# Adding and turning two result rows per token with ordinary matmuls instead of a VectorE sum and transposes

## The chip, the core and the metric

The kernel runs on one core of one Trainium2 chip. The metric is the device time of one execution in microseconds (us). Three runs of the kernel before gave 939.94, 940.37 and 942.62 us; the median is 940.37 us.

## What is computed

The input `x` holds 16 images of 128 channels by 32 x 32 positions in float32. A channel attention block (layer norm, q/k/v, softmax over 32 x 32 channel pairs, output projection) is added to `x`. Then every one of the 16384 tokens goes through a mixture of experts: a gate picks two of eight experts, each expert is a 128 -> 512 -> 128 network with gelu, and the two results are weighted and added to the token. Cut to what matters here, with the last lines those that the change touches:

```
x = x + attention(_ln_c(x))
t = _to_tokens(x)                       # (image, token, channel)
xf = _ln_t(t)
top_w, top_i = top_k(xf @ Wg + bg, 2);  top_w = softmax(top_w)
out = sum over e of w_dense[:, e] * (gelu(xf @ W1[e] + b1[e]) @ W2[e] + b2[e])
x = _from_tokens(t + out, x)            # back to (image, channel, token)
```

## The kernel before, in words

The kernel is written with explicit semaphores; each engine runs its own list of instructions in program order. It has three stretches.

In the first (`phase1`), the 16 images go through attention, layer norm and gating in a software pipeline whose order is fixed by hand-written tables of places (`PLACE_0` to `PLACE_2`). Normalised token rows are scattered by GpSimd into a DRAM array `rows`, sorted by expert. Two of its TensorE steps serve below as a measure: `gram_mm` (L427) multiplies eight 128 x 128 float32 blocks of an image and accumulates them in PSUM, eight calls of `matmul` per image, and `x2_turn` (L487) turns eight blocks of an image by a matmul with `ident_wg` (the identity and eight more columns) as the moving operand, again eight calls of `matmul` per image.

In the second (`phase2`), pairs of 384-row tiles go through the experts. Each weighted result row of 128 floats is scattered by GpSimd to the DRAM array `outs`, which holds, for each token, its two result rows side by side.

The third (`phase3`) is the stretch that the change touches. It goes over the 16 images, `n` from 0 to 15, with `par = n % 2`:

- SyncE's queue (`load_z`, L381) loads the 1 MB of `outs` that belongs to image `n` into one of six buffers `z_all[n % 6]`, laid out as 128 partitions x 8 blocks (`SUBS`) x 2 results (`TOP`) x 128 channels. Load 6 and later wait until the buffer has been read (L391).
- VectorE adds the two results of every token, `z_add` (L1119), into `zsum[par]`, a view of the tile `f_tm`.
- TensorE turns the eight blocks of `zsum[par]` with eight transposes against the identity, `result_turn` (L580), into `pZ[par]`. These are two PSUM tensors of two banks each, `pT` for even images and `pX2` for odd ones. The transposes are recorded under L402, the line of the helper `turn_all`.
- VectorE adds `pZ[par]` to the image in SBUF, `result` (L1126). The 16 images were brought back from DRAM while the second stretch ran.
- ScalarE's queue stores the image, `store` (L764), 512 KB each.

VectorE's program order is `z_add(0), result(0), z_add(1), result(1), ...`, because `phase3` calls its pieces image by image. `result_turn(n)` also waits for `result(n - 2)`, which frees its PSUM tensor. A trace writes `pX` for the tile that the code calls `pX2`.

Of the kernel before, what the change touches and what calls it, by code (L numbers as in the profile page):

```python
# [27 lines left out]
ALU = mybir.AluOpType  # L28
# [4 lines left out]
IMAGES, C, TOKENS = 16, 128, 1024  # L33
# [5 lines left out]
E, HID, TOP = 8, 512, 2  # L39
BLOCKS = HID // P  # L40
SUBS = TOKENS // P
# [55 lines left out]
def build(nc, x, ln_gamma, ln_beta, W_qkv, temperature, W_out, b_out, Wg, bg, W1, b1, W2, b2, out, rows, outs, x2d):  # L97
    ctx = ExitStack()
    with ctx:
        def sb(name, shape, dt=F32):  # L100
            return ctx.enter_context(nc.sbuf_tensor(name, shape, dt))

        def sb2(name, shape, dt=F32):
            return [sb(f"{name}{i}", shape, dt) for i in range(2)]

        def sem(name):
            return ctx.enter_context(nc.semaphore(name))
# [17 lines left out]
        ident, ones, before, other_head = (sb(n, [P, P]) for n in ("ident", "ones", "before", "other_head"))  # L125
# [29 lines left out]
        f_tm = sb2("f_tm", [P, SUBS, ROW])  # L155
# [26 lines left out]
        z = sb2("z", [P, SUBS, TOP, C])  # L182
        z_all = z + [images[:, n:n + 2, :].rearrange("p n (s k c) -> p (n s) k c", k=TOP, c=C) for n in range(IMAGES, BUFFERS + E * W_IMAGES, 2)]
        image = lambda n: images[:, bass.ds(n, 1), :].rearrange("p n t -> p (n t)")
        zsum = [t[:, :, 0:C] for t in f_tm]

        stage = [t[:, :, :, :].rearrange("p s k c -> p (s k c)")[:, 0:2 * HID] for t in z]
        fill = z[1][:, :, :, :].rearrange("p s k c -> p (s k c)")[:, 0:2 * SUBT * ROW].rearrange("p (s r) -> p s r", r=ROW)
# [15 lines left out]
        pZ = [pT, pX2]  # L204
# [8 lines left out]
            fold_steps lg_ready top_steps dtop_ready etop_ready ranks_done gate_steps rows_ready send_due  # L213
            ident_copied table_steps table_ready fill_ready
            xg_turned xh_ready xl_ready up_done gelu_done hi_by_act hi_by_vec lo_done down_done y_out y_turned
            marks_copied mark_steps y_scaled orow_ready copied masked z_added z_turned result_ready""".split()
        S = {n: sem(n) for n in names}
        sem2 = lambda name: [sem(f"{name}{i}") for i in range(2)]
        x_loaded, xr_loaded, x2_stored, w_staged, xg_loaded, outs_sent = map(
# [1 line left out]
        z_loaded = [sem(f"z_loaded{i}") for i in range(len(z_all))]  # L221
# [9 lines left out]
        sub_of = lambda s: slice(s * P, (s + 1) * P)  # L231
# [12 lines left out]
        def phase1(engine, pieces, extra=()):  # L244

            order = [(place(name, n), fn, n) for n in range(IMAGES) for name, fn in pieces]
            order += [(at, fn, 0) for at, fn in extra]
            for _, fn, n in sorted(order, key=lambda piece: piece[0]):
                fn(n, n % 2)
# [24 lines left out]
        def phase3(engine, *pieces):  # L274

            for n in range(IMAGES):
                for piece in pieces:
                    piece(n, n % 2)
# [3 lines left out]
        def _(sp):  # L282
# [98 lines left out]
            def load_z(n):  # L381
                b = n % len(z_all)
                sp.dma_start(z_all[b][:, :, :, :].rearrange("p s k c -> p (s k c)"), outs_v[n]).then_inc(z_loaded[b], 16)
# [4 lines left out]
                sp.wait_ge(outs_sent[j], all_pairs * (16 * SUBT) + 16)  # L388
            for n in range(IMAGES):
                if n >= len(z_all):  # L390
                    sp.wait_ge(S["z_added"], n - len(z_all) + 3)  # L391
                load_z(n)
            for par in range(2):
                sp.wait_ge(result_stored[par], 16 * IMAGES // 2)
# [3 lines left out]
        def _(pe):  # L398
            def turn_all(dst, src, n, done):

                for s in range(n):
                    mm = pe.transpose(dst[:, sub_of(s)], src(s), ident[:, :])  # L402
                mm.then_inc(done, 1)
# [174 lines left out]


            def result_turn(n, par):  # L580
                pe.wait_ge(S["result_ready"], n + 1)
                pe.wait_ge(S["z_added"], n + 3)
                turn_all(pZ[par], lambda s: zsum[par][:, s, :], SUBS, S["z_turned"])

            pe.sem_inc(S["z_turned"], 2)
            phase3(pe, result_turn)


# [183 lines left out]
        def _(ve):  # L772
# [343 lines left out]
            phase2(ve, lasts, turn)  # L1116


            def z_add(n, par):  # L1119
                b = n % len(z_all)  # L1120
                ve.wait_ge(z_loaded[b], n // len(z_all) * 16 + 16)
                ve.wait_ge(S["z_turned"], n + 1)
                zk = z_all[b]
                ve.tensor_tensor(zsum[par], zk[:, :, 0, :], zk[:, :, 1, :], ALU.add).then_inc(S["z_added"], 1)  # L1124

            def result(n, par):  # L1126
                ve.wait_ge(S["z_turned"], n + 3)
                ve.tensor_tensor(image(n), pZ[par][:, :], image(n), ALU.add).then_inc(S["result_ready"], 1)

            ve.sem_inc(S["z_added"], 2)  # L1130
            ve.sem_inc(S["result_ready"], 2)
            ve.wait_ge(x2_back, 16 * IMAGES)
            phase3(ve, z_add, result)


        @block.gpsimd
# [75 lines left out]
```

## Time and profile before

| | |
|---|---|
| three runs, median | 940.37 us |
| the profiled execution, device time | 939.76 us |
| its span, first to last instruction | 938.0 us |
| granted TensorE clock, mean | 0.883 |
| TensorE matmul / VectorE / GpSimd / ScalarE busy | 77% / 70% / 59% / 57% |

The profiled execution's device time is 1.76 us longer than its span. A row of the timeline gives start, duration, engine, line, operation, `out<-in`, the number of merged instructions, and in brackets the idle time of the engine ahead of it and what ended it. PE is TensorE's matmul, PEld its weight load, DVE VectorE, SPq and ACTq the DMA-issuing queues of SyncE and ScalarE. The granted clock of TensorE is a share of 2.4 GHz: 1.00 is 2.4 GHz and 0.50 is 1.2 GHz. `x8` in a row counts the instructions that the chip recorded, which need not be the number of calls in the code.

### The profile page before, as it was taken

How to read it: one execution, taken by the hardware profiler on the slowest of the kernel's cores; microseconds unless marked ns; L12 is line 12 of the kernel's file. 1: busy time of each engine (PE TensorE's matmuls, PEld its weight loads, DVE VectorE, ACT ScalarE, POOL GpSimd, SP SyncE). 2: the span in 40 equal slices, each digit the busy share in tenths (PEclk: the TensorE clock that was granted, in tenths of full speed). 3: DMA queues.
4: the chain of work that ended last, by engine and by line, in shares of the span. 5: the costliest groups of instructions: out<-in, count | busy, mean ns of one | idle time of the engine just before them, and what ended most of it. 6: DMA issues, size and time to landing. Idle time of an engine off the chain costs nothing.

```text
span 938.0 us, 16820 instructions
## 1 busy us (share of the span) xinstructions
PE 720.5 (77%) x4193; PEld 661.2 (70%) x4193; DVE 658.4 (70%) x2132; ACT 534.7 (57%) x1195; POOL 557.4 (59%) x552
## 2 busy tenths in 40 slices
PE   5776757777677520299999999999999999993443
PEld 4665546555566410299999999999999999992332
DVE  3688888888878741177777787777777777772554
ACT  3556456565455410177777777777777777771000
POOL 1037777777777777356766666667666667674000
PEclk9889998999988765599999999999999999997555
DMA  5153635335333223222324252244325322524992
GB/s 193 39 179 101 210 120 167 120 123 183 105 120 119 95 75 124 64 65 80 121 84 160 76 162 85 84 153 123 129 80 198 86 80 77 172 66 172 416 401 113
DMA packets 53335, 124.78 MB, mean 133 GB/s; under 512 B 13081, under 2 KB 29250, under 8 KB 51234
## 3 DMA queue, kind: packets, MB, share of 16 engines
q1 hardware_dynamic: 29858, 77.09, 25.3%
q0 software_dynamic: 17088, 35.55, 11.0%
q10 hardware_dynamic: 6336, 11.54, 3.4%
q8 instruction: 20, 0.33, 0.1%
q14 instruction: 33, 0.27, 0.1%
HBM read 65.35 MB, written 58.79 MB: 132 GB/s over the span
## 4 chain that ended last, share of the span: by engine, by line
PE 56%; POOL 18%; DVE 10%; issue 10%; DMA 2%; ACT 2%; SPq 1%; POOLq 1%; DVEq 0%; ACTq 0%
POOL rows L1146 17%; PE pR L402 7%; PE pM L407 7%; PE pM L408 7%; PE pM L409 7%; PE pT L407 3%; PE pT L409 3%; PE pT L408 3%; PE pX L407 3%; PE pX L409 3%; PE pX L408 3%; PE pT L402 3%; DVE f_tm L1124 2%; PE pX L402 2%; DVE stats L781 2%
## 5 line engine op out<-in xcount | busy, mean ns | idle before, releaser
L1166 POOL DMA_INDIRECT outs<-y_tm,orow x276 | 305.8, 1108 | 164.2 <-DVE y_tm L1076 99.7
L1146 POOL DMA_INDIRECT rows<-f_tm,slot x256 | 247.7, 968 | 134.1 <-issue 78.7
L1048 DVE TENSOR_TENSOR hl<-t_cm,hh 128x768 fp32r<-128x768 f32 x184 | 176.8, 961 | 50.6 <-ACT hh L723 47.0
L407 PE MATMUL pM<-hh,weights 128*128 128x384 f32 x368 | 127.8, 347 | 0.0
L408 PE MATMUL pM<-hl,weights 128*128 128x384 f32 x368 | 123.9, 337 | 0.0
L409 PE MATMUL pM<-hh,weights 128*128 128x384 f32 x368 | 123.8, 336 | 0.0
L713 ACT ACTIVATE t_cm<-pT,cols 128x384 f32<-128x384 f32 x184 | 97.1, 579 | 38.3 <-PE pT L409 38.3
L713 ACT ACTIVATE t_cm<-pX,cols 128x384 f32<-128x384 f32 x184 | 97.1, 573 | 0.0
L723 ACT ACTIVATE hh<-t_cm 128x768 fp32r<-128x768 f32 x92 | 77.9, 847 | 30.2 <-PE pM L409 24.8
L1036 DVE TENSOR_TENSOR xl<-pR,xh 128x384 fp32r<-128x384 f32 x92 | 51.3, 557 | 50.6 <-ACT xh L704 49.6
L402 PE MATMUL pR<-ident,xg 128*128 128x128 f32 x276 | 47.0, 280 | 40.7 <-DMA xg<-rows 39.3
L704 ACT ACTIVATE xh<-pR 128x384 fp32r<-128x384 f32 x92 | 45.2, 492 | 46.3 <-PE pR L402 40.8
L728 ACT ACTIVATE y_cm<-pM,cols 128x384 f32<-128x384 f32 x92 | 53.6, 583 | 29.0 <-PE pM L409 29.0
L408 PEld LDWEIGHTS pM<-hl,weights 128*128 128x128 f32 x368 | 69.2, 188 | 0.0
L407 PEld LDWEIGHTS pM<-hh,weights 128*128 128x128 f32 x368 | 69.1, 188 | 0.0
L409 PEld LDWEIGHTS pM<-hh,weights 128*128 128x128 f32 x368 | 69.0, 188 | 0.0
L487 PE MATMUL pX<-ident_wg,images 128*128 128x136 f32 x192 | 39.0, 375 | 38.0 <-DVE images L878 37.9
L407 PE MATMUL pT<-xh,weights 128*128 128x384 f32 x184 | 66.4, 361 | 0.0
L402 PEld LDWEIGHTS pR<-ident,xg 128*128 128x128 f32 x276 | 31.6, 143 | 47.3 <-issue 45.6
L1076 DVE TENSOR_TENSOR y_tm<-pR,wrow 128x384 f32<-128x384 f32 x92 | 51.0, 555 | 18.5 <-PE pR L402 18.5
L487 PEld LDWEIGHTS pX<-ident_wg,images 128*128 128x128 f32 x192 | 34.3, 264 | 42.0 <-DVE images L878 42.0
L409 PE MATMUL pT<-xh,weights 128*128 128x384 f32 x184 | 62.4, 339 | 0.0
(186 smaller groups left out, 1637.2 us busy)
## 6 DMA issues: line engine op xcount, KB each, us to landing
xg<-rows SPq DMA_DIRECT2D x92, 198.0 KB
images<-in_x SPq DMA_DIRECT2D x32, 512.0 KB, 4.1
images<-outs SPq DMA_DIRECT2D x10, 1024.0 KB, 12.1
x2d<-images SPq DMA_DIRECT2D x16, 512.0 KB, 4.9
images<-x2d SPq DMA_DIRECT2D x16, 512.0 KB
out<-images ACTq DMA_DIRECT2D x16, 512.0 KB, 7.6
rows<-z SPq DMA_DIRECT2D x16, 396.0 KB, 3.4
z<-outs SPq DMA_DIRECT2D x6, 1024.0 KB, 10.1
```

The costliest lines, as they stand in the source:

```text
L402: mm = pe.transpose(dst[:, sub_of(s)], src(s), ident[:, :])
L407: pe.matmul(dst, ah, bh, start=start, stop=False)
L408: pe.matmul(dst, ah, bl, start=False, stop=False)
L409: return pe.matmul(dst, al, bh, start=False, stop=stop)
L487: mm = pe.matmul(x2_tm[par][s], x_res[par][:, sub_of(s)], ident_wg[:, :], start=True, stop=True)
L713: act.activation(h[half][:, tile_of(k)], pU[half * HALF + k], ACT.Gelu, bias=B1(e, half * HALF + k)).then_inc(S["gelu_done"], 1)
L723: act.activation(hh[half][:, :], h[half][:, 0:HALF * TILE], ACT.Copy).then_inc(S["hi_by_act"], 1)
L728: act.activation(y_cm[j][:, :], pD[j], ACT.Identity, bias=B2(e)).then_inc(S["y_out"], 1)
L1036: ve.tensor_tensor(xl[j][:, :], pX, xh[j][:, :].bitcast(F32), ALU.subtract).then_inc(S["xl_ready"], 1)
L1048: ve.tensor_tensor(hl[half][:, :], h[half][:, 0:HALF * TILE], hh[half][:, :].bitcast(F32), ALU.subtract)\
L1146: po.indirect_dma_start(rows[:, :], bass.IndirectOffsetOnAxis(ap=slot[par][:, k, s:s + 1], axis=0), f_tm[par][:, s, :], None).then_inc(row ...
L1166: po.indirect_dma_start(outs[:, :], bass.IndirectOffsetOnAxis(ap=orow[j][:, s:s + 1], axis=0), y_tm[j][:, s, :], None).then_inc(outs_sent[ ...
```

## The change

The VectorE sum `z_add`, its buffer `zsum` and its semaphore `z_added` are gone. TensorE now reads both result rows of a token straight from the loaded buffer: for each of the eight blocks it does two calls of `matmul` with the block as the stationary operand and the identity as the moving one, the first starting an accumulation in PSUM and the second adding to it. So the 8 transposes of an image become 16 calls of `matmul`. `result_turn` waits for the load itself, and loads 6 to 15 wait for `z_turned` (the turn of the buffer's last user is done) in place of `z_added`.

```diff
-        zsum = [t[:, :, 0:C] for t in f_tm]
...
                 if n >= len(z_all):
-                    sp.wait_ge(S["z_added"], n - len(z_all) + 3)
+                    sp.wait_ge(S["z_turned"], n - len(z_all) + 3)
                 load_z(n)
...
             def result_turn(n, par):
+                b = n % len(z_all)
+                pe.wait_ge(z_loaded[b], n // len(z_all) * 16 + 16)
                 pe.wait_ge(S["result_ready"], n + 1)
-                pe.wait_ge(S["z_added"], n + 3)
-                turn_all(pZ[par], lambda s: zsum[par][:, s, :], SUBS, S["z_turned"])
+                for s in range(SUBS):
+                    for k in range(TOP):
+                        mm = pe.matmul(pZ[par][:, sub_of(s)], z_all[b][:, s, k, :], ident[:, :], start=k == 0, stop=k == TOP - 1)
+                mm.then_inc(S["z_turned"], 1)
...
-            def z_add(n, par):
-                b = n % len(z_all)
-                ve.wait_ge(z_loaded[b], n // len(z_all) * 16 + 16)
-                ve.wait_ge(S["z_turned"], n + 1)
-                zk = z_all[b]
-                ve.tensor_tensor(zsum[par], zk[:, :, 0, :], zk[:, :, 1, :], ALU.add).then_inc(S["z_added"], 1)
-
             def result(n, par):
                 ve.wait_ge(S["z_turned"], n + 3)
                 ve.tensor_tensor(image(n), pZ[par][:, :], image(n), ALU.add).then_inc(S["result_ready"], 1)
 
-            ve.sem_inc(S["z_added"], 2)
             ve.sem_inc(S["result_ready"], 2)
             ve.wait_ge(x2_back, 16 * IMAGES)
-            phase3(ve, z_add, result)
+            phase3(ve, result)
```

## Rows read from the trace of the kernel before

**Rows 1.** The page: span, and the granted clock in 40 slices, in tenths.

```profile
span 938.0 us, 16820 instructions
...
PEclk9889998999988765599999999999999999997555
```

**Rows 2.** Timeline, 868.5 to 877.5 us (start, us, engine, line, operation, idle before).

```profile
872.11 1.22 DVE L1124 TENSOR_TENSOR f_tm<-images 128x1024 f32<-128x1024 f32 x1
...
873.47 1.94 PE L402 MATMUL pT<-ident,f_tm 128*128 128x128 f32 x8 [2.54 <-DVE f_tm L1124]
875.45 1.23 DVE L1128 TENSOR_TENSOR images<-pT,images 128x1024 f32<-128x1024 f32 x1 [2.12 <-PE pT L402]
876.59 1.22 DVE L1124 TENSOR_TENSOR f_tm<-images 128x1024 f32<-128x1024 f32 x1
```

**Rows 3.** Waits, 858 to 938 us (waiter, releaser, us in total, times, longest).

```profile
PE pX L402 <- DVE f_tm L1124: 20.3, 8, 2.5
DVE images L1128 <- PE pX L402: 17.0, 8, 2.1
```

**Rows 4.** Groups by line and shape, 858 to 938 us (count, busy us, mean ns).

```profile
L402 PE MATMUL pX<-ident,f_tm 128*128 128x128 f32 x64 | 15.5, 424 | 20.3 <-DVE f_tm L1124 20.3
L402 PE MATMUL pT<-ident,f_tm 128*128 128x128 f32 x64 | 15.5, 424 | 31.0 <-DVE f_tm L1124 31.0
...
L1128 DVE TENSOR_TENSOR images<-pT,images 128x1024 f32<-128x1024 f32 x8 | 9.8, 1225 | 17.0 <-PE pT L402 17.0
```

**Rows 5.** One line's instructions, L427 and L487 (count: ns least, median, most).

```profile
L427 PE MATMUL pM<-images x256: 274/275/582, 15.0 to 303.1; 128*128 128x128 f32 x128
...
L487 PE MATMUL pX<-ident_wg,images x192: 279/431/596, 39.7 to 335.7; 128*128 128x136 f32 x192
L487 PE MATMUL pR<-ident_wg,images x64: 279/431/434, 41.2 to 336.1; 128*128 128x136 f32 x64
```

**Rows 6.** Timeline of TensorE, two L427 bursts, from 281.3 and from 28.7 us.

```profile
281.47 1.95 PE L427 MATMUL pM<-images 128*128 128x128 f32 x16
...
28.80 3.61 PE L427 MATMUL pM<-images 128*128 128x128 f32 x16 [0.51 <-ACT images L593]
```

**Rows 7.** Stretches (length; busy PE, PEld, DVE, ACT, POOL; clock, DMA share, GB/s).

```profile
298.00:300.00 2.00, 2.00 (x11) 2.00 (x10) 0.15 (x1) 2.00 (x6) 1.41 (x2) 0.50 0.22 74
300.00:302.00 2.00, 2.00 (x13) 2.00 (x12) 1.68 (x8) 0.09 (x1) 1.47 (x2) 0.56 0.49 181
302.00:304.00 2.00, 2.00 (x21) 2.00 (x19) 1.72 (x11) 1.17 (x5) 1.61 (x2) 1.00 1.00 258
...
394.00:396.00 2.00, 2.00 (x8) 2.00 (x7) 0.63 (x2) 1.15 (x3) 0.00 (x0) 0.50 0.40 101
396.00:398.00 2.00, 2.00 (x11) 1.96 (x10) 0.69 (x1) 1.97 (x4) 0.00 (x0) 0.67 0.33 110
398.00:400.00 2.00, 2.00 (x13) 2.00 (x12) 1.93 (x6) 1.64 (x4) 0.00 (x0) 1.00 0.00 0
```

**Rows 8.** Stretches of the last part; columns as in Rows 7.

```profile
862.00:868.00 6.00, 1.94 (x8) 1.57 (x8) 2.74 (x3) 0.00 (x0) 0.00 (x0) 0.50 1.01 423
868.00:912.00 44.00, 19.39 (x80) 15.67 (x80) 22.77 (x20) 0.00 (x0) 0.00 (x0) 0.50 1.01 419
912.00:938.00 26.00, 9.70 (x40) 7.84 (x40) 12.29 (x11) 0.00 (x0) 0.00 (x0) 0.50 0.31 125
```

**Rows 9.** DMA queues, 858 to 938 us (packets, MB, share of 16 engines).

```profile
q1 hardware_dynamic: 2304, 16.78, 50.9%
q10 hardware_dynamic: 2304, 8.39, 25.7%
q8 instruction: 1, 0.02, 0.1%
```

**Rows 10.** Chain and timeline: first load, first sum, last turn, last result.

```profile
858.11 4.93 DMA z<-outs
...
863.13 1.23 DVE L1124 TENSOR_TENSOR f_tm<-z 128x1024 f32<-128x1024 f32 x1 [11.28 <-DMA z<-outs]
...
931.71 1.94 PE L402 MATMUL pX<-ident,f_tm 128*128 128x128 f32 x8 [2.54 <-DVE f_tm L1124]
933.68 1.22 DVE L1128 TENSOR_TENSOR images<-pX,images 128x1024 f32<-128x1024 f32 x1 [2.12 <-PE pX L402]
```

More of the change, by code:

```diff
@@ L215, in build @@
             xg_turned xh_ready xl_ready up_done gelu_done hi_by_act hi_by_vec lo_done down_done y_out y_turned
-            marks_copied mark_steps y_scaled orow_ready copied masked z_added z_turned result_ready""".split()
+            marks_copied mark_steps y_scaled orow_ready copied masked z_turned result_ready""".split()
         S = {n: sem(n) for n in names}
```

## The prediction

> **What bounds the kernel now.** I read the page first, for where the last stretch begins and at which clock it runs. The clock digit falls to 5 for the last four slices [rows 1], that is 1.2 GHz from about 855 us on. Then I read the timeline of one image in that stretch [rows 2]. It shows three things that take turns. The VectorE sum starts at 872.11 us. The eight transposes start 1.36 us later, at 873.47. The final add starts 1.98 us after that, at 875.45. The next sum starts 1.14 us later, at 876.59. Together that is 4.48 us per image. The waits say the same from the other side [rows 3]: TensorE waits 2.5 us for the sum, and VectorE waits 2.1 us for the transposes. So neither engine is full. VectorE's program order sum(n), result(n), sum(n+1) makes a closed circle of the three steps, and 4.48 us is its length.
>
> The circle runs from the first sum at 863.13 us to the last result, which starts at 933.68 [rows 10]. The DMA engines aren't the limit all the way: they are full up to 912 us, but at 31% after that [rows 8]. So the loads are ahead, and the end of the stretch belongs to the circle.
>
> **What the change removes.** Sixteen sums of about 1.22 us leave VectorE, and with them the circle: VectorE then holds only result(n), 1.225 us per image [rows 4]. TensorE can turn image n+1 while VectorE adds image n, since the two use different PSUM tensors. result(n-2), which must have freed the tensor, is done long before: it ends about 1.3 us after turn(n-2) does, and turn(n-1) lies between. So VectorE's 16 x 1.225 = 19.6 us hide under TensorE, except the last one. That cover would be gone only if a turn took less than a result.
>
> **What it adds on TensorE, counted in records.** This is the term that decides, and the count of calls in the code misleads here. The transposes of the last stretch are 16 images x 8 = 128 calls, and the profile has 64 + 64 = 128 records of them [rows 4], so one record per call. Ordinary float32 matmuls differ. `gram_mm` (L427) has 16 x 8 = 128 calls and 256 records, and `x2_turn` (L487) also has 128 calls and 192 + 64 = 256 records [rows 5]. So each ordinary float32 call is two weight loads and two matmuls, and the 16 new calls of an image are 32 records where there were 8.
>
> The price of a record comes from the accumulating bursts of L427, the same operation and size as the new one. At the full clock 16 records spread over 1.95 us, the last of which lasts 0.275 us: (1.95 - 0.275) / 15 = 0.1117 us from start to start [rows 5, 6]. At the half clock I take the transposes: 8 records in 1.94 us, of 0.424 us each, (1.94 - 0.424) / 7 = 0.217 us [rows 2, 4]. The L427 burst that ran almost wholly at the half clock agrees: (3.61 - 0.275) / 15 = 0.222 [rows 6]. So an image costs 32 x 0.1117 = 3.57 us at the full clock and 32 x 0.217 = 6.94 us at the half clock. Before, it was 4.48. The change gains at one clock and loses at the other.
>
> **Which clock.** TensorE will come to this stretch idle and at 0.50. From the first landing on it works without a break: the first turn lasts longer than the 2.5 us in which the next megabyte lands at 420 GB/s [rows 8]. The trace has such bursts. From 394 us TensorE is busy 2.00 of 2.00 us at 0.50, the clock is at 0.67 in the next 2 us, and it is at 1.00 from 398 on [rows 7]. From 298 it is also busy throughout, with these very matmuls (L487, then L427), at 0.50 and 0.56, and at 1.00 from 302 on [rows 7]. So I take 5 us at the half clock, with 3 and 7 as bounds, and then the full clock. Work at the half clock goes on at about half the speed, so 5 us of it cost 5 x (1 - 0.1117 / 0.217) = 2.4 us (bounds 1.5 and 3.4).
>
> **Moved waits.** TensorE now waits for the load itself. Behind this wait in its queue stand only later turns, and VectorE's results wait for those. SyncE's queue now releases load n after turn(n-6) and not after sum(n-6). The first release comes near 869 us, about 5 us later than before, and load 6 isn't wanted before the seventh turn, at 863.2 + 2.4 + 6 x 3.57 = 887. Of the first six loads (6.3 MB) some 2.6 MB are then still to move, so the queue doesn't run dry and the later release costs nothing. Without that stock each release would cost up to a load's latency, 4.93 us when nothing else moves [rows 10].
>
> **Are the DMA engines late next?** The stretch moves 16.78 + 8.39 = 25.17 MB [rows 9], which is 1.57 MB or 3.75 us per image at 420 GB/s, a little over TensorE's 3.57. But the loads start 5 us ahead of TensorE and have six buffers. From 860.5 us the total needs 25.17 / 0.42 = 59.9 us, to 920.4, while TensorE alone needs until about 923. So I put DMA waits at nothing, with 0 to 4 us as bounds; the upper end is one bare load's latency.
>
> **Code.** TensorE's instructions of the stretch grow from 256 to 1024 loads and matmuls. One 16 KB fetch on the instruction queue lies in the stretch now [rows 9]; some four would then be needed. Nothing in the trace shows a stall from it: between 302 and 304 us TensorE ran 21 matmuls and 19 weight loads in 2 us with the DMA engines full [rows 7], and the new rate is 64 per 3.57 us, slightly less. I take nothing, with 0 to 4 us as bounds.
>
> **The sum.** TensorE starts at 863.2 us, right after the first landing (the first sum started at 863.13 [rows 10]). It works 16 x 3.57 = 57.2 us, plus 2.4 for the slow start, plus 0.2 for the last record's drain: 923.0. Before, the last turn ended at 931.71 + 1.94 = 933.65 [rows 10] and the span at 938.0, 4.35 us later: a result, a store and its landing, unchanged. So the span becomes 923.0 + 4.35 = 927.4 us, 10.6 us less. Against the profiled execution's own 939.76 us that is 929.2. The median of the runs, 940.37, lies 0.6 above that execution, so I forecast 929.7 us. With the bounds of slow start, DMA and code the forecast case covers about 927 to 936.
>
> **The rivals.**
>
> A, the forecast: TensorE bounds the stretch at the full clock.
>
> B, slower than before: the clock doesn't hold. Each image at the half clock costs 6.94 - 3.57 = 3.37 us more, and from 10.6 / 3.37 = 3.1 such images on, the change loses. With all 16, TensorE ends at 863.2 + 16 x 6.94 = 974.2, the span at 978.6, and the time is 981; with half of them it is about 956. For it speaks that this very stretch runs at 0.50 throughout [rows 8], 128 identity turns and all. Against it speak the two stretches of unbroken work above, which both ended at 1.00 [rows 7], and that the last stretch is at work for only 19.39 of 44 us [rows 8].
>
> The Trainium skill, page "Perfetto Trace Analysis", section "Optimizing Tensor Performance", speaks against the change: "Ensure logical transpose operations use transpose, as opposed to a standard matmul." Taken as a verdict it would put the time above the one before, on the side of B; the rows support its premise, two records to one, but leave the verdict to the clock. The page "TensorE: Matmul & The Clock Gate", section "Part 4: PE-mode transpose", says that transposes do not bring the engine to its full clock as matmuls do. By that, the 0.50 of the stretch before says little about the stretch after, which lowers the chance of B; no row here separates it from the idle time.
>
> C, faster than forecast: an ordinary call with the identity is recorded once, like a transpose. Then TensorE needs 16 x 0.1117 = 1.8 us per image and the DMA engines bound the stretch: all bytes moved at 920.4, with the last receipt a span of about 921 and a time of about 923.5. The 256 records of L487, also a turn by an identity, speak against it [rows 5].
>
> D, a new wait: TensorE starves, either because stores, now issued every 3.57 us, take the loads' share, or because its code comes late. A stall of 3 to 12 us beyond the bounds' middle gives 933 to 942. For it speaks the DMA load of 3.75 us per image; against it this count: stores of 0.52 MB every 3.57 us leave 273 of 420 GB/s, the loads move 4.4 MB before the first store at 871, and the other 12.4 MB then take 45 us, to 916, while TensorE wants the last image at 919.
>
> That the change doesn't do what it says can't be: the sums are gone from the program.
>
> **How the numbers follow.** A 0.80, B 0.07, C 0.04, D 0.09. The predicted time is A's. About 0.3% (2.8 us) is what a measurement of this kernel can tell from no change, so faster means below 937.5 and slower above 943.2. A and C are faster, and so are about two thirds of D: 0.80 + 0.04 + 0.05 = 0.89. Of B nearly all is slower: 0.07, with 0.01 from D. The rest, 0.03, lies between. For the range I take A with its bounds, and with it the near parts of C and D: 925 to 936.
>
> **What would show it.** In the profile after, the timeline of the last stretch should have 32 records of TensorE per image, 3.57 us from turn to turn once the clock is at 1.00, no idle time between turns, and VectorE waiting about 2.3 us for each. The first turn should last near 6 us. If it is 16 records per image, C holds; if the clock column shows 0.50 past 875 us, B; if TensorE's idle time names a DMA or "issue", D. The forecast would be wrong above all if the clock falls again between turns.

## The result and the profile after

The changed kernel takes 929.59 us (median of four runs, 928.82 to 930.98) against 940.15 us before (four runs). The ratio of the two is 0.9884, with a 95% interval from 0.9862 to 0.9906: 1.2% faster. The forecast was 929.7 us. The profiled execution took 930.11 us, with a span of 928.4 us.

The page of the changed kernel, with the clock row that answers to [rows 1]; its last three digits were 5 before:

```profile
span 928.4 us, 17556 instructions
...
PEclk9879999898898765599999999999999999999799
```

The chain of waits of the changed kernel, from the first load on (start, us, what); the rows left out repeat the pattern. L585 is the line of the new matmuls; L1124, the sum's line before, is now that of the final add:

```profile
859.75 5.12 DMA z<-outs
864.92 5.47 PE pT L585 x32
870.39 3.57 PE pX L585 x32
873.96 3.57 PE pT L585 x32
...
920.41 3.59 PE pX L585 x32
924.02 1.23 DVE images L1124
```

Where the chain before went from VectorE to TensorE and back, it now stays on TensorE. Each image is 32 records and 3.57 us, and only the first takes longer.

The timeline of the changed kernel shows the cover under which VectorE now works; it answers to [rows 2]:

```profile
877.37 3.74 PE L585 MATMUL pX<-ident,images 128*128 128x128 f32 x32
...
877.57 1.23 DVE L1124 TENSOR_TENSOR images<-pT,images 128x1024 f32<-128x1024 f32 x1 [2.35 <-PE pT L585]
```

The final add of one image runs from 877.57 to 878.80 us, while TensorE is at work on the next from 877.37 to 881.11. VectorE is idle for 2.35 us ahead of each add, which costs nothing.

Stretches of the changed kernel, columns as in [rows 7]; they answer to [rows 8]:

```profile
862.00:868.00 6.00, 3.08 (x14) 3.08 (x15) 0.00 (x0) 0.00 (x0) 0.00 (x0) 0.50 1.01 418
868.00:874.00 6.00, 6.00 (x54) 6.00 (x53) 1.23 (x2) 0.00 (x0) 0.00 (x0) 0.97 1.02 423
...
880.00:912.00 32.00, 32.00 (x289) 32.00 (x289) 11.02 (x9) 0.00 (x0) 0.00 (x0) 1.00 1.01 422
...
918.00:924.00 6.00, 5.99 (x54) 5.79 (x52) 1.33 (x2) 0.00 (x0) 0.00 (x0) 1.00 0.48 195
```

TensorE is busy for 32.00 of 32 us at the full clock from 880 to 912. The DMA engines are full beside it (1.01), so the two limits lie close together.

The groups of the changed kernel by line and shape, 850 to 929 us:

```profile
L585 PE MATMUL pX<-ident,images 128*128 128x128 f32 x160 | 18.7, 275 | 0.0
L585 PE MATMUL pT<-ident,images 128*128 128x128 f32 x160 | 18.7, 275 | 0.0
...
L585 PE MATMUL pT<-ident,z 128*128 128x128 f32 x96 | 12.9, 300 | 12.0 <-DMA z<-outs 12.0
...
L585 PE MATMUL pX<-ident,z 128*128 128x128 f32 x96 | 11.2, 275 | 0.0
```

That is 160 + 160 + 96 + 96 = 512 records for 256 calls, two each, where the transposes had 128 for 128 [rows 4]. The DMA queues of the changed kernel, 858 to 929 us, have four code fetches where one stood in [rows 9]:

```profile
q8 instruction: 4, 0.07, 0.3%
```

The start of the last stretch moves by some microseconds from one kernel's profiled execution to another's, because of what comes before. So the experiments are compared from the issue of the first load to the end of the span. The five kernels for which no median is given below ran once each:

| kernel | span, us | first load issued, us | from there to the end, us |
|---|---|---|---|
| before | 938.0 | 858.11 | 79.9 |
| the change | 928.4 | 859.75 | 68.6 |
| 32 transposes per image | 928.6 | 861.67 | 66.9 |
| one result row | 921.9 | 857.79 | 64.1 |
| 36 matmuls ahead of the first load | 925.2 | 856.81 | 68.4 |
| 52 matmuls ahead of the first load | 922.8 | 856.02 | 66.8 |
| sum kept, one image ahead | 924.5 | 859.47 | 65.0 |
| one PSUM tensor | 952.0 | 858.53 | 93.5 |
| two load buffers | 963.5 | 859.50 | 104.0 |
| sum kept, ordinary matmuls | 955.4 | 857.01 | 98.4 |

### The profile page after: what moved, and what is told of

The parts are those of the page before. It is cut to its first block, busy times and chain, and to the rows that moved or that the text cites. A ratio compares the mean times of both kernels' runs of the same rounds, so it can differ in the third digit from the quotient of the medians.

```text
span 928.4 us, 17556 instructions
## 1 busy us (share of the span) xinstructions
PE 751.7 (81%) x4577; PEld 698.7 (75%) x4577; DVE 639.4 (69%) x2116; ACT 534.9 (58%) x1195; POOL 559.5 (60%) x552
## 4 chain that ended last, share of the span: by engine, by line
PE 60%; POOL 18%; DVE 8%; issue 8%; DMA 2%; ACT 2%; SPq 1%; POOLq 1%; ACTq 0%; DVEq 0%
POOL rows L1141 17%; PE pR L401 7%; PE pM L406 7%; PE pM L408 7%; PE pM L407 7%; PE pT L406 3%; PE pT L408 3%; PE pT L407 3%; PE pX L406 3%; PE pX L408 3%; PE pX L407 3%; PE pT L585 3%; PE pX L585 3%; DVE stats L784 2%; PE pM L426 1%
## 5 line engine op out<-in xcount | busy, mean ns | idle before, releaser
L486 PE MATMUL pX<-ident_wg,images 128*128 128x136 f32 x192 | 42.5, 400 | 38.3 <-DVE images L881 38.2
L486 PEld LDWEIGHTS pX<-ident_wg,images 128*128 128x128 f32 x192 | 37.8, 288 | 42.6 <-DVE images L881 42.6
```

Of the source, the lines that this page charges most:

```text
L486: mm = pe.matmul(x2_tm[par][s], x_res[par][:, sub_of(s)], ident_wg[:, :], start=True, stop=True)
```

## The experiments

**The sum kept, but one image ahead.** Was it the doubled work on TensorE that helped, or only that the circle is broken? This is the kernel before with one line of order changed.

```diff
-            phase3(ve, z_add, result)
+            z_add(0, 0)
+            for n in range(IMAGES):
+                if n + 1 < IMAGES:
+                    z_add(n + 1, (n + 1) % 2)
+                result(n, n % 2)
```

> The kernel before, with the VectorE sum of image n+1 put ahead of the final add of image n. Theory: the change won because it broke the circle sum, turn, add; TensorE's doubled records are a price, not a gain. Then this kernel, with 8 transposes per image, is faster than the change too: VectorE holds 1.22 + 1.23 = 2.45 us per image, TensorE 1.94 at the half clock, and the loads and stores 1.57 MB / 0.42 = 3.75 us bound the stretch; a span of 921 to 924 and a time of 923 to 926. Rival: the gain came from taking the sum off VectorE; then the order matters little and the time stays within 3 us of 940.

It took 923.98 us (median of five runs), inside the theory's 923 to 926. The ratio to the kernel before is 0.984 with an interval from 0.9827 to 0.9854, which lies wholly below the interval of the change. The profiled execution was the slowest of the five, 926.27 us, and its span of 924.5 us is just above the theory's 921 to 924. Its timeline, with sums that start 3.73 us apart, and a stretch:

```profile
898.23 1.23 DVE L1124 TENSOR_TENSOR f_tm<-images 128x1024 f32<-128x1024 f32 x1 [1.34 <-DMA images<-outs]
899.37 1.22 DVE L1128 TENSOR_TENSOR images<-pX,images 128x1024 f32<-128x1024 f32 x1
...
899.60 1.94 PE L402 MATMUL pT<-ident,f_tm 128*128 128x128 f32 x8 [1.76 <-DVE f_tm L1124]
901.96 1.23 DVE L1124 TENSOR_TENSOR f_tm<-images 128x1024 f32<-128x1024 f32 x1 [1.37 <-DMA images<-outs]
```

```profile
880.00:912.00 32.00, 16.75 (x70) 13.80 (x71) 20.89 (x18) 0.00 (x0) 0.00 (x0) 0.50 1.02 424
```

From the sixth image on VectorE waits for the load, 1.33 to 1.42 us per image, and not for the turn, save at the last image. TensorE does its eight transposes in 1.94 us at the half clock (0.50 from 880 to 912 us) and has time left. So the gain of the change comes from breaking the circle; its extra records are what it pays. By the ratios this version is 0.4% faster than the change, about 4 us, and it has the lowest median of all here that compute the whole result, though it is not clear of the kernel with 52 matmuls below, whose interval overlaps.

**One result row left out.** What is next behind TensorE? Here the second result row is still loaded, but TensorE doesn't read it, so half of the matmuls are gone and the result isn't the whole one.

```diff
-                    for k in range(TOP):
-                        mm = pe.matmul(pZ[par][:, sub_of(s)], z_all[b][:, s, k, :], ident[:, :], start=k == 0, stop=k == TOP - 1)
+                    mm = pe.matmul(pZ[par][:, sub_of(s)], z_all[b][:, s, 0, :], ident[:, :], start=True, stop=True)
```

> The changed kernel without the second result row: 8 matmuls, 16 records per image. It shows what is next behind TensorE. Theory: 16 x 0.1117 = 1.79 us per image at the full clock, 3.47 at the half clock, both below 3.75 us of loads and stores, so the DMA engines bound it: a span of 921 to 924, 5 to 7 us below the changed kernel, whatever the clock does. Rival: the DMA engines bound the changed kernel already; then the span stays within 1 us of 928.

```profile
908.05 2.05 PE L584 MATMUL pX<-ident,z 128*128 128x128 f32 x16 [1.66 <-DMA z<-outs]
...
911.74 2.05 PE L584 MATMUL pT<-ident,images 128*128 128x128 f32 x16 [1.64 <-DMA images<-outs]
```

```profile
880.00:912.00 32.00, 17.16 (x135) 15.44 (x134) 11.02 (x9) 0.00 (x0) 0.00 (x0) 1.00 1.02 426
```

Its timeline has TensorE idle for 1.6 us per image, waiting for loads that land every 3.7 us; the clock stays at 1.00 all the same. From the first load to the end are 64.1 us, 4.5 less than with the change. So TensorE is the limit of the change, and the DMA engines stand 4 to 5 us behind it.

**One PSUM tensor.** Does the final add lie under the turns for nothing? With one tensor it can't.

```diff
-        pZ = [pT, pX2]
+        pZ = [pT, pT]
...
-                pe.wait_ge(S["result_ready"], n + 1)
+                pe.wait_ge(S["result_ready"], n + 2)
```

> The changed kernel with one PSUM tensor in place of two, so that each turn waits for the final add of the image before. It takes away the cover under which the final add costs nothing. Theory: the add, 1.23 us, and the two handovers come back onto the path, 3.57 + 0.2 + 1.23 + 0.1 = 5.1 us per image if the clock holds at 1.00, a span near 951, slower than the kernel before; if the clock falls back in the gaps, 8.4 us per image and a span near 1003. Rival: the gain doesn't hang on the second PSUM tensor; then the span stays within 2 us of 928.

The chain of waits, and a stretch:

```profile
869.42 1.24 DVE images L1124
870.79 3.82 PE pT L585 x32
874.64 1.24 DVE images L1124
876.01 3.82 PE pT L585 x32
```

```profile
880.00:900.00 20.00, 14.55 (x124) 14.10 (x125) 4.75 (x4) 0.00 (x0) 0.00 (x0) 1.00 0.98 335
```

An image now takes 876.01 - 870.79 = 5.22 us, and the span is 952.0 us, as the theory had it (951): 24.9 us more from the first load to the end. TensorE waits 1.4 us per image, and the clock stays at 1.00 all the same. The records alone, without the overlap, make the kernel slower than before.

**Two load buffers.** Does the stock of loads hide the later release?

```diff
-        z_all = z + [images[:, n:n + 2, :].rearrange("p n (s k c) -> p (n s) k c", k=TOP, c=C) for n in range(IMAGES, BUFFERS + E * W_IMAGES, 2)]
+        z_all = z
```

> The changed kernel with two load buffers in place of six. It takes away the stock of loads that hides the later release. Theory: a load's latency of 4.9 us (alone) to 8 us (beside stores) shows once in two images, (4.9 + 3.6) / 2 = 4.3 to 5.8 us per image, a span of 939 to 964. Rival: loads are fast enough without a stock; the span stays within 2 us of 928.

The chain of waits:

```profile
874.71 8.32 DMA z<-outs
883.08 5.48 PE pX L585 x32
888.57 7.30 DMA z<-outs
```

The loads are on the chain, 5.76 to 8.81 us each, and the span is 963.5 us, at the upper end of what was expected. Against two, the six buffers are worth 35 us to this kernel. A small part of that is the clock, which fell three times in or after longer waits: the turn at 883.08 took 5.48 us, where most turns took 3.85.

**Transposes in place of matmuls.** Is it the kind of instruction that brings the full clock, or that TensorE has no breaks? Here each matmul is two transposes into the same place, so the number of records is the same, and the two rows are not added.

```diff
-                        mm = pe.matmul(pZ[par][:, sub_of(s)], z_all[b][:, s, k, :], ident[:, :], start=k == 0, stop=k == TOP - 1)
+                        for again in range(2):
+                            mm = pe.transpose(pZ[par][:, sub_of(s)], z_all[b][:, s, k, :], ident[:, :])
```

> The changed kernel with each of its 16 matmuls of an image replaced by two transposes into the same place, so 32 records per image as before, but the two rows are not added. Theory 1 (TensorE's unbroken work brings the full clock, whatever its kind): 3.57 us per image, the same span as the changed kernel, 927 to 929. Theory 2 (the Trainium skill, page TensorE: Matmul & The Clock Gate, Part 4: transposes do not bring the engine to its full clock): 0.50 throughout, 32 x 0.217 = 6.9 us per image, a span near 865 + 111 + 4 = 980.

The stretches:

```profile
862.00:868.00 6.00, 1.53 (x7) 1.53 (x8) 0.00 (x0) 0.00 (x0) 0.00 (x0) 0.50 0.87 335
868.00:874.00 6.00, 6.00 (x49) 6.00 (x48) 1.23 (x1) 0.00 (x0) 0.00 (x0) 0.85 1.02 427
874.00:880.00 6.00, 6.00 (x57) 6.00 (x56) 2.41 (x2) 0.00 (x0) 0.00 (x0) 1.00 1.00 394
```

Transposes without a break reach 1.00 as the matmuls do. Theory 1 holds, and what the page "TensorE: Matmul & The Clock Gate" of the Trainium skill says in its Part 4, that transposes don't bring the engine to its full clock, doesn't hold in this run; the measurement decides. So transposes as such don't keep the clock at 0.50. Whether only the breaks kept it there in the kernel before is not shown. Two of the kernels above work in much the same rhythm and differ: eight transposes of 1.94 us in all with about 1.8 us between them stayed at 0.50 (one image ahead), and sixteen matmul records of 2.05 us in all with 1.6 us between them stayed at 1.00 (one result row). But the second came to its breaks from 7.5 us of unbroken work that had raised the clock, and the first never had such a stretch.

**The sum kept, with ordinary matmuls.** What does the clock do where TensorE has breaks? This is the kernel before, its eight transposes made into eight matmuls.

```diff
-                turn_all(pZ[par], lambda s: zsum[par][:, s, :], SUBS, S["z_turned"])
+                for s in range(SUBS):
+                    mm = pe.matmul(pZ[par][:, sub_of(s)], zsum[par][:, s, :], ident[:, :], start=True, stop=True)
+                mm.then_inc(S["z_turned"], 1)
```

> The kernel before, with its 8 transposes of the summed rows replaced by 8 ordinary matmuls (16 records), the VectorE sum and the order kept. It asks what TensorE's clock does when ordinary matmuls come in a circle with gaps. Theory 1 (the clock rises only where TensorE works with hardly a break): 0.50 throughout, 1.36 + 16 x 0.217 + 0.2 + 1.14 = 6.2 us per image, a span near 966. Theory 2 (ordinary matmuls bring the full clock in spite of gaps): 1.36 + 1.79 + 0.2 + 1.14 = 4.5 us per image, a span near 938.

The chain of waits, and then the stretches:

```profile
863.47 3.77 PE pT L584 x16
...
898.58 2.04 PE pT L584 x16
...
903.14 3.40 PE pX L584 x16
```

```profile
862.00:880.00 18.00, 10.58 (x48) 9.89 (x48) 6.77 (x6) 0.00 (x0) 0.00 (x0) 0.60 1.00 411
880.00:900.00 20.00, 10.71 (x61) 10.05 (x62) 8.59 (x8) 0.00 (x0) 0.00 (x0) 0.74 0.92 351
900.00:920.00 20.00, 10.02 (x54) 9.13 (x52) 9.40 (x8) 0.00 (x0) 0.00 (x0) 0.74 0.80 288
920.00:940.00 20.00, 12.20 (x63) 11.54 (x64) 7.10 (x7) 0.00 (x0) 0.00 (x0) 0.69 0.25 101
940.00:955.00 15.00, 5.96 (x35) 5.23 (x33) 5.94 (x5) 0.00 (x0) 0.00 (x0) 0.84 0.26 105
```

Neither theory was right. The clock goes up and down: turns of 16 records take anything between 2.04 and 3.77 us, the mean clock is 0.60 to 0.84, and the span of 955.4 us lies between the two expectations (938 and 966). This is the mechanism of rival B: the clock doesn't hold. Here it came with the breaks of 2.5 us ahead of each turn that the circle makes, and the change has no breaks. Not every break does it: with one result row and with one PSUM tensor the breaks were 1.6 and 1.4 us, and the clock held at 1.00.

**Matmuls ahead of the first load.** Is the first turn of 5.47 us long because of the clock? TensorE multiplies the identity by itself while it waits, first `WARM` = 36 times.

```diff
+            for i in range(WARM):
+                pe.matmul(pZ[i % 2][:, 0:P], ident[:, :], ident[:, :], start=True, stop=True)
             pe.sem_inc(S["z_turned"], 2)
             phase3(pe, result_turn)
```

> The changed kernel with 36 more float32 matmuls of the identity (72 records) on TensorE while it waits for the first load. Theory: the clock is at 1.00 when the first load lands, so the first turn takes 3.7 us in place of 5.47 and the span falls by 1.7 us, to 925.5 to 927.5. Rival: the first turn is long for another reason (its loads, its code); then it stays near 5.4 us and the span near 928.4.

With 36 the first turn still took 5.46 us. The median of four runs was 927.35 us, a ratio of 0.988 with an interval from 0.9865 to 0.9895, which overlaps that of the change; from the first load to the end it took 68.4 us in place of 68.6. The first turn is the rival's number, but the stretches and the timeline show that it doesn't settle the question:

```profile
858.00:862.00 4.00, 0.24 (x2) 0.21 (x2) 0.00 (x0) 0.00 (x0) 0.00 (x0) 1.00 0.89 360
862.00:868.00 6.00, 6.00 (x41) 6.00 (x41) 0.64 (x1) 0.00 (x0) 0.00 (x0) 0.72 1.00 423
```

```profile
857.75 0.28 PE L590 MATMUL pX<-ident 128*128 128x128 f32 x1
...
861.79 5.46 PE L586 MATMUL pT<-ident,z 128*128 128x128 f32 x32 [3.76 <-DMA z<-outs]
```

The added matmuls ran at the full clock that the expert stretch had left, so they were over at 858.03 us. After 3.76 us of idling the first turn began, and the clock fell during it. So a longer row follows, with 52.

> As the kernel with 36 matmuls ahead of the first load, with 52 of them (104 records, 11.6 us at the full clock), so that they end just ahead of the first landing: with 36 they ended 3.8 us early and the clock was back at 0.50 one microsecond into the first turn. Theory: the clock stays at 1.00, the first turn takes 3.7 us in place of 5.46, and the span from the first landing to the end falls by 1.7 us. Rival: the first turn is long for another reason and stays near 5.4 us.

```profile
861.01 3.84 PE pT L586 x32
864.85 3.57 PE pX L586 x32
```

```profile
861.00:867.00 6.00, 5.99 (x53) 5.99 (x54) 1.22 (x1) 0.00 (x0) 0.00 (x0) 1.00 1.00 423
```

With 52, the chain of waits has a first turn of 3.84 us, at a clock of 1.00 all the way. From the first load to the end are 66.8 us in place of 68.6. The theory holds: the slow start is the clock, and it is worth 1.6 us (5.47 - 3.84). The other 0.2 us is the first load, which took 4.95 us here and 5.12 us with the change. The median was 924.91 us, a ratio of 0.9851 with an interval from 0.9835 to 0.9868; this includes an earlier start of the stretch in these executions, which the added matmuls weren't shown to cause.

## Why the prediction was right

- **The circle is the bound, and it goes.** Shown: 4.48 us per image became 3.57, and moving the sum ahead alone, with TensorE's work untouched, made the kernel faster still.
- **Two records per float32 call, counted at L427 and L487** [rows 5]. Shown: 512 records, 3.57 us per image at the full clock, the forecast to the second decimal. This count was the step on which the time hung. Counting calls alone would have given rival C, about 923.5.
- **The clock.** Right in kind, too dear in size. The 5 us at the half clock were about 3.4: TensorE started at 864.92 and the clock was at 0.97 on average from 868 on. The first turn cost 5.47 - 3.74 = 1.7 us more than the others, not 2.4; it lasted 5.5 us, not 6. The 52 matmuls showed that this is the clock's cost. One reading was wrong: [rows 1] has the digit 5 in its last three slices, not four, after a 7. The time of about 855 us holds all the same: in that trace the clock is 0.85 from 854 to 855 us and 0.50 from 855 to 856. And one argument against rival B has no support here: the sentence on transposes in the Trainium skill, page "TensorE: Matmul & The Clock Gate", Part 4, by which I lowered B's chance, doesn't hold for the 32 transposes, and what kept the stretch before at 0.50 stays open. The other argument, unbroken work, did hold: the change has no breaks, and its clock is 1.00 from 874 us to the last turn. The broken turns of the ordinary matmuls with the sum kept show B's mechanism; the shorter breaks of two other kernels didn't bring it.
- **Waits, DMA engines and code at nothing.** Shown for the waits and the DMA engines: TensorE has no idle time between turns. The stock of six buffers covers 35 us, the second PSUM tensor 25 us. The DMA engines' own limit was a little higher than I had it: rival C's span of 921 is 62.9 us from the first load to the end, and the run with one result row needs 64.1. For code, four fetches came where four were forecast, and TensorE didn't stop for them.
- **The sum.** From the first load to the end I had 927.4 - 858.1 = 69.3 us; it took 68.6, the 0.7 being the cheaper slow start. Against that, the stretch began 1.6 us later in this execution than in the one before. So the span was 928.4 and not 927.4. The later start and the cheaper slow start make 0.9 us more in sum, and the forecast had allowed 0.6 us for the median above the profiled execution, where the median came out 0.5 us below it. That the median lies about 0.1 us from the forecast is therefore luck; the runs scatter from 928.82 to 930.98.
- **What the forecast didn't ask** is whether the work had to go to TensorE at all. It didn't: the same two VectorE instructions in another order give 923.98 us.

## What to carry to other kernels

Where two engines wait for each other by turns, write the circle down step by step and look for an order that breaks it before moving work: putting the next image's first step ahead of this image's last one beat the move. Price a new instruction by the records of the same form in the trace, not by calls in the code, and at both clocks. Before trusting the price at the full clock, check which breaks the engine will have: here the clock held through breaks of 1.4 us (one PSUM tensor) and 1.6 us (one result row) per image, fell again and again with breaks of 2.5 us (the sum kept, with ordinary matmuls), and fell three times with breaks of up to 3.3 us (two load buffers). And check what hides the waits themselves: here the second PSUM tensor (25 us) and the six load buffers (35 us).

## What the runs showed that was not expected

Transposes alone, 32 per image without a break, ran at 1.00, 3.49 us per image, even slightly below the 3.57 us of the matmuls. With breaks, ordinary matmuls ran at a clock that went up and down between its two levels for the whole stretch (means of 0.60 to 0.84), and from the first load to the end they took 18.5 us more than the transposes that they replaced. And a row of matmuls meant to keep the clock at 1.00 left the first turn at 5.46 us when it ended 3.76 us early, though the clock was still at 1.00 when the first load landed.
